# Waiting for gathered states by tile, storing the last unit by tile, and placing the carry product between head sums

### What does this kernel compute?

```python
for hop in range(3):
    if hop == 0:
        Kj = relu(K[row] + ef)
        msg = norm[:, None, None, None] * einsum('ehi,ehj->ehij', Kj, V[row])
        M = segment_sum(msg, col, num_segments=n)
        ...
    else:
        M = segment_sum(norm[:, None, None, None] * M[row], col, num_segments=n)
        ...
    H = einsum('nhi,nhij->nhj', Q, M)
    nrm = sqrt(sum((H / sqrt_d) ** 2, axis=-1))
    H = H / maximum(1, nrm)[..., None]
    hidden = hidden + hopwise[hop + 1] * H
```

### Which lines change?

- Every tile's gather raises a semaphore of its own (a ring of 16; the semaphores of two earlier stages are used again for it), and ScalarE waits for one tile at a time instead of for the unit's four.
- The last unit's states of hops 0 and 1 are stored in four pieces of 256 KB, each as soon as its tile is accumulated; all other units are stored as before.
- In hop 1's last unit, VectorE leaves the query products of the last two tiles until after the last accumulation.
- In hop 1, the last full group's eight head sums are split: four run before the carry product, four after it; before, all eight ran ahead of it.

```diff
-        def state_no(hop, u):
-            return 16 * EH * ((hop - 1) * len(range(u % 4, CU, 4)) + u // 4 + 1)
+        def state_no(hop, t):
+            b = t % RG
+            before = edge_rows_in(2 * AU - RI + (b - 2 * AU) % RI) if b < RI else (
+                landed(CU - 1, b - RI, RT, 16 * EH) if b < RI + RT else 0)
+            return before + 16 * ((hop - 1) * len(range(b, T, RG)) + t // RG + 1)
+        def states_kept(b):
+            return landed(CU - 1, b, 3) + (16 * (EH - 1) if b == LAST % 3 else 0)
...
                 u = g - D0
-                if 0 <= u < CU:
+                if 0 <= u < LAST:
                     sync.wait_ge(acc_h, EH * (u + 1))
                     sync.dma_start(by_slot(d_m[1])[:, u * EH:(u + 1) * EH, :], acch[u % 3][:, :, :]).then_inc(m1_kept[u % 3], 16)
+                if u == LAST:
+                    for k in range(EH):
+                        t = u * EH + k
+                        sync.wait_ge(acc_h, t + 1)
+                        sync.dma_start(by_slot(d_m[1])[:, t:t + 1, :], acch[u % 3][:, k:k + 1, :]).then_inc(m1_kept[u % 3], 16)
...
-                            bounds_check=top_m, oob_is_err=False).then_inc(state_in[u % 4], 16)
+                            bounds_check=top_m, oob_is_err=False).then_inc(tile_in[t % RG], 16)
...
-                        act.wait_ge(state_in[u % 4], state_no(hop, u))
                         for k in range(EH):
                             t = u * EH + k
+                            act.wait_ge(tile_in[t % RG], state_no(hop, t))
                             wait(act, multiplied, (hop - 1) * T + t - len(pw) + 1)
...
+            def head_sum(hop, m, r):
+                ph, k = (phd if hop == 1 else phx)[m % 2], group_of(m)
+                part = pr[m % 2][:, 0:k, :].rearrange("p t (h i j) -> p (t h) i j", h=HEADS, i=HD)[:, :, r, :]
+                ins = ten.matmul(ph[:, 0:k * D].rearrange("p (c j) -> p c j", j=HD), ident[:, :], part,
+                                 start=(r == 0), stop=(r == HD - 1))
+                if r == HD - 1:
+                    ins.then_inc(headed, 1)
+            def carry_state():
+                ten.wait_ge(acc_h, T)
+                ten.matmul(bank[7][:, :], carry[:, :], acch[LAST % 3][:, EH - 1, :], start=True,
+                           stop=True).then_inc(carried, 1)
...
-                    if hop == 1 and u == CU - 1:
-                        ten.wait_ge(acc_h, T)
-                        ten.matmul(bank[7][:, :], carry[:, :], acch[(CU - 1) % 3][:, EH - 1, :], start=True,
-                                   stop=True).then_inc(carried, 1)
+                    if hop == 1 and u == LAST:
+                        carry_state()
+                        for r in range(HD // 2, HD):
+                            head_sum(1, GROUPS - 2, r)
...
-                        for r in range(HD):
...
+                        for r in range(HD // 2 if hop == 1 and m == GROUPS - 2 else HD):
+                            head_sum(hop, m, r)
...
-                            vec.tensor_tensor(ihj(pr[m % 2][:, u % 2 * EH + k, :]), ihj(pw[t % len(pw)][:, :]),
-                                              over_j(Q[:, t, :]), ALU.mult).then_inc(multiplied, 1)
+                            if hop == 2 or u < LAST or k < EH - 2:
+                                by_query(hop, t)
+                        if hop == 1 and u == LAST:
+                            for k in range(EH - 2, EH):
+                                by_query(hop, u * EH + k)
```

More of the change, by code:

```diff
@@ L51 @@
 R1E = 6
+RG = 16
+LAST = CU - 1
 E1, E2 = 2 * HT, 2 * HT + 2 * EH
@@ L325, in gnn @@
                                                                              "prep_v", "prep_a"))
-        consts_set, flags_set, mats_set, masks_set, tail_set, tail_kept = (
-            sem(n) for n in ("consts_set", "flags_set", "mats_set", "masks_set", "tail_set", "tail_kept"))
-        edge_in = sems("edge_in", RI)
+        consts_set, flags_set, mats_set, masks_in, tail_set, tail_kept = (
+            sem(n) for n in ("consts_set", "flags_set", "mats_set", "masks_then_end_rows_in", "tail_set", "tail_kept"))
+        tile_in = sems("tile_in", RG)
+        edge_in, row_in = tile_in[0:RI], tile_in[RI:RI + RT]
         squared_e, squared_d, squared2_e, squared2_d = (sem(n) for n in ("squared_e", "squared_d", "squared2_e", "squared2_d"))
@@ L332, in gnn @@
         v_own, a_own = sem("vec_steps"), sem("act_steps")
-        endr_in = sem("endr_in")
         srow_in, drow_in = sems("srow_in", 3), sems("drow_in", 3)
@@ L345, in gnn @@
                              "copied2_d", "mm3_d", "res_d"))
-        row_in, th_in, ef_in = sems("row_in", RT), sems("th_in", 3), sems("ef_in", 3)
+        th_in, ef_in = sems("th_in", 3), sems("ef_in", 3)
         turned_z, copied_z, kv_z, q_mm, k_done, v_done, q_done = (
@@ L351, in gnn @@
         carried, crow_set, put, got = sem("carried"), sem("crow_set"), sem("put"), sem("got")
-        mg_zero, state_in = sem("mg_zero"), sems("state_in", 4)
+        mg_zero = sem("mg_zero")
         weighted, multiplied, headed, acc_h, g_done, masked, summed_x = (
@@ L441, in _ @@
             for to, what in ((endc[:, :, :], ends_col), (mask[:, :, :, :], masks)):
-                sync.dma_start(to, what).then_inc(masks_set, 16)
+                sync.dma_start(to, what).then_inc(masks_in, 16)
             for g in range(END + 1):
@@ L460, in _ @@
                         for k, row in enumerate((0, VE - 1)):
-                            sync.dma_start(endr[:, 2 * c + k, :], ag[row:row + 1, c * HALF:(c + 1) * HALF, :]).then_inc(endr_in, 16)
+                            sync.dma_start(endr[:, 2 * c + k, :], ag[row:row + 1, c * HALF:(c + 1) * HALF, :]).then_inc(masks_in, 16)
                 if g == B0 + 4:
@@ L497, in _ @@
                 u = g - C0 - 2
-                if 0 <= u < CU:
+                if 0 <= u < LAST:
                     sync.wait_ge(acc_z, EH * (u + 1))
                     sync.dma_start(by_slot(d_m[0])[:, u * EH:(u + 1) * EH, :], accz[u % 3][:, :, :]).then_inc(m0_kept[u % 3], 16)
+                if u == LAST:
+                    for k in range(EH):
+                        t = u * EH + k
+                        sync.wait_ge(acc_z, t + 1)
+                        sync.dma_start(by_slot(d_m[0])[:, t:t + 1, :], accz[u % 3][:, k:k + 1, :]).then_inc(m0_kept[u % 3], 16)
                 u = g - D0
-                if 0 <= u < CU:
+                if 0 <= u < LAST:
                     sync.wait_ge(acc_h, EH * (u + 1))
                     sync.dma_start(by_slot(d_m[1])[:, u * EH:(u + 1) * EH, :], acch[u % 3][:, :, :]).then_inc(m1_kept[u % 3], 16)
+                if u == LAST:
+                    for k in range(EH):
+                        t = u * EH + k
+                        sync.wait_ge(acc_h, t + 1)
+                        sync.dma_start(by_slot(d_m[1])[:, t:t + 1, :], acch[u % 3][:, k:k + 1, :]).then_inc(m1_kept[u % 3], 16)
                 for hop, start in ((1, D0), (2, E0)):
@@ L516, in _ @@
                     for b in range(3):
-                        sync.wait_ge(m1_kept[b], landed(CU - 1, b, 3))
+                        sync.wait_ge(m1_kept[b], states_kept(b))
                 if f is not None and 0 <= f + 2 < CU:
@@ L562, in _ @@
                 for b in range(3):
-                    pool.wait_ge(kept[b], landed(CU - 1, b, 3))
+                    pool.wait_ge(kept[b], states_kept(b))
                 if hop == 1:
@@ L973, in _ @@
                         i, k = (hop - 1) * GROUPS + m, group_of(m)
-                        ph = phd[m % 2] if hop == 1 else phx[m % 2]
                         ten.wait_ge(multiplied, (hop - 1) * T + 2 * EH * m + k)
@@ L1107, in prep_tiles @@
             def prep_tiles():
-                vec.wait_ge(masks_set, 32)
+                vec.wait_ge(masks_in, 32)
                 for c in range(2):
@@ L1166, in join, with by_query @@
                                          ALU.mult, ALU.add).then_inc(acc_z, 1)
+            def by_query(hop, t):
+                u, pw = t // EH, pwd if hop == 1 else pwx
+                vec.tensor_tensor(ihj(pr[u // 2 % 2][:, u % 2 * EH + t % EH, :]), ihj(pw[t % len(pw)][:, :]),
+                                  over_j(Q[:, t, :]), ALU.mult).then_inc(multiplied, 1)
             def each_row(q):
@@ L1287, in _ @@
                     vec.wait_ge(fixes, 1)
-                    vec.wait_ge(endr_in, 64)
+                    vec.wait_ge(masks_in, 32 + 64)
                     vec.tensor_tensor(fixs[:, :, :], pfl[0:HALF, 0:4 * D].rearrange("p (k f) -> p k f", f=D), endr[:, :, :],
@@ L1350, in _ @@
                     for b in range(3):
-                        vec.wait_ge(m0_kept[b], landed(CU - 1, b, 3))
+                        vec.wait_ge(m0_kept[b], states_kept(b))
                     own.add(vec.memset(acch[2][:, EH - 1, :], 0.0))
```

### What did one profiled run look like?

One profiled execution on the slowest core, in us unless ns is written; L12 is line 12 of the kernel. 1 busy time (PEld: TensorE's weight loads), 2 busy tenths in 40 slices (PEclk: granted clock), 3 DMA queues, 4 the chain that ended last, 5 costly groups with the idle time before them and its releaser, 6 DMA issues. The chain is left out here.

```text
span 1678.5 us, 21574 instructions
## 1 busy us (share of the span) xinstructions
PE 1293.5 (77%) x5794; PEld 791.8 (47%) x5794; DVE 1434.1 (85%) x2664; ACT 1009.5 (60%) x2692; POOL 1204.0 (72%) x1185
## 2 busy tenths in 40 slices
PE   3888888898899758887846777774777999777771
PEld 3666666666666535555522333332333444455551
DVE  6889988899999849999988999994556887899991
ACT  4998998699999835555534555553555655233330
POOL 7777777777775077777727777774777777777776
PEclk9999998999999878889867989987999999888885
DMA  5465544466666459999966888884354455466640
GB/s 134 104 129 118 128 127 114 134 162 169 163 163 149 111 145 336 332 318 330 332 227 243 297 303 310 304 301 153 96 160 143 143 149 148 130 179 175 170 134 16
DMA packets 281214, 313.80 MB, mean 187 GB/s; under 512 B 169009, under 2 KB 198569, under 8 KB 268550
## 3 DMA queue, kind: packets, MB, share of 16 engines
q1 hardware_dynamic: 224166, 246.39, 47.3%
q0 software_dynamic: 56928, 66.04, 15.5%
HBM read 214.54 MB, written 161.32 MB: 224 GB/s over the span
## 5 line engine op out<-in xcount | busy, mean ns | idle before, releaser
L981 PE MATMUL bank<-product,ident 128*128 128x512 f32 (+1 forms) x800 | 384.1, 637 | 136.4 <-DVE product L1373 136.4
L578 POOL DMA_INDIRECT state<-state_hop,slot_of_src x392 | 398.0, 1015 | 125.9 <-issue 108.1
L751 ACT ACTIVATE bank<-state,norm 128x512 f32<-128x512 f32 x392 | 251.1, 679 | 256.0 <-DMA state<-state_hop,slot_of_src 223.5
L1373 DVE TENSOR_TENSOR product<-bank,queries 128x512 f32<-128x512 f32 x392 | 261.0, 686 | 91.1 <-ACT bank L751 89.6
L981 PEld LDWEIGHTS bank<-product,ident 128*128 128x128 f32 x800 | 161.2, 207 | 357.6 <-issue 184.2
L554 POOL DMA_INDIRECT row_of_src<-node_rows,pos_int x196 | 195.7, 998 | 114.7 <-issue 57.6
L540 POOL DMA_INDIRECT x_edges<-in_x,dst_tiles x196 | 211.3, 1078 | 61.8 <-issue 58.5
L540 POOL DMA_INDIRECT x_edges<-in_x,src_tiles x196 | 199.1, 1016 | 62.6 <-issue 55.7
L594 POOL DMA_INDIRECT out<-rows,dst_out x196 | 193.6, 988 | 59.8 <-issue 57.6
L1371 DVE SCALAR_TENSOR_TENSOR acc<-acc,same_as_before,bank 128x512 f32<-128x512 f32 x196 | 144.9, 739 | 15.8 <-ACT bank L751 15.1
L1165 DVE SCALAR_TENSOR_TENSOR acc<-acc,same_as_before,bank 128x512 f32<-128x512 f32 x196 | 144.4, 737 | 0.0
(11 more groups left out here) (220 smaller groups left out, 2746.1 us busy)
## 6 DMA issues: line engine op xcount, KB each, us to landing
state_hop<-acc SPq DMA_DIRECT2D x98, 1024.0 KB, 4.6
x_nodes<-in_x SPq DMA_DIRECT2D x49, 256.0 KB, 4.1
src_row<-in_src_row SPq DMA_DIRECT2D x49, 256.0 KB, 3.7
out<-out_rows SPq DMA_DIRECT2D x49, 256.0 KB, 4.2
dst_row<-in_dst_row SPq DMA_DIRECT2D x49, 256.0 KB, 3.8
kv_rows<-kv SPq DMA_DIRECT2D x49, 256.0 KB
gg<-head_sums SPq DMA_DIRECT2D x98, 128.0 KB
kv_back<-kv_rows SPq DMA_DIRECT2D x49, 256.0 KB
```

Source lines behind the costliest of these rows:

```text
L578: pool.indirect_dma_start(out=mg[u % 4][:, k, :], out_offset=None, in_=d_m[hop - 1], in_offset=bass.IndirectOffsetOnAxis(ap=sidx[:, t:t + ...
L751: act.activation(pw[t % len(pw)][:, :], mg[u % 4][:, k, :], ACT.Copy, scale=wn12[:, t:t + 1]).then_inc(weighted, 1)
L981: ins = ten.matmul(ph[:, 0:k * D].rearrange("p (c j) -> p c j", j=HD), ident[:, :], part, start=(r == 0), stop=(r == HD - 1))
L1373: vec.tensor_tensor(ihj(pr[m % 2][:, u % 2 * EH + k, :]), ihj(pw[t % len(pw)][:, :]), over_j(Q[:, t, :]), ALU.mult).then_inc(multiplied, 1)
```

### How fast was the old version?

| what | value |
| --- | --- |
| median of 3 runs | 1678.81 us (1677.08 to 1679.23) |
| span of the profiled execution | 1678.5 us |
| busy: DVE, PE, POOL, ACT | 85%, 77%, 72%, 60% |
| state gathers (L578), 392 | 398.0 us busy, 1015 ns each, idle before them 125.9 us (108.1 of it issue) |
| scatters to `out` (L594), 196 | 193.6 us busy, 988 ns each, idle before them 59.8 us (57.6 of it issue) |
| POOL between 1140 and 1420 us, idle before state gathers | issue 56.4 us (185 times, longest 0.3), ScalarE 3.0 us (10 times, longest 0.3), landing of the carry rows 3.7 us |
| POOL from 1415 us on, idle before scatters | issue 57.6 us (189 times, longest 0.3), landing of earlier scatters 2.1 us (7 times, longest 0.3) |
| store of a unit of states, 1 MB, issue to landing | 4.6 us median of 98; 3.8 us for the one issued at the end of hop 0 |

### Did it help?

Faster: a run takes 0.54% less time than it did.

The changed kernel takes 1670.93 us (median of 12 runs, 1669.26 to 1678.68); the kernel before, timed beside it in 12 runs, 1681.12 us. The ratio is 0.9946, with a 95% interval of 0.9933 to 0.9959: 0.54% faster, which is 9.1 us of 1681.12 (6.9 to 11.3). The median of the kernel before is 2.3 us higher here than in its first three runs (1678.81).

A forecast was written before the change was run, and what follows sets the result against it. GpSimd was taken to bound the kernel from 875 us on. Gains of 6.0 to 6.7 us between hops 1 and 2 and 0.56 between 0 and 1 were summed as 6.5 off 1678.8: 1672.3 us, range 1669.0 to 1676.0.

The forecast's parts named there:

- GpSimd sets the time, so only its pauses count: From 875 us to the end: GpSimd's indirect DMAs follow at 0.3 us gaps; only its two pauses between hops can shrink.
- VectorE does the tiles as they come: End of hop 1: last accumulation starts some 0.75 us after the last tile lands, ending near 1137.85 instead of 1142.00.
- Half the head sums: TensorE, end of hop 1: half the sums should be over by the last accumulation's end, so the carry product follows at once.
- From product to copy 1.06 us, to the scatter 1.42 more: Between hops 1 and 2: 1.06 us from carry product to ScalarE's copy, then 1.42 to GpSimd's scatter, giving 1140.4.
- The 256 KB store lands in about 3 us: Last store of hop 1: estimated below the 3.8 us of 1 MB, so the scatter starts by 1141.1.
- Between hops 0 and 1, 0.56 us: Hop 0's end: without waiting for the store, GpSimd's scatter would begin at 869.60 instead of 870.16.
- The way to no gain: Hop 2: new pacing doubles the 5 us of stretched gathers and the small store lands as late as the large; 1678.2 us.

The follow-up runs named there:

- a kernel that differs only in hop 2: The changed kernel with ScalarE waiting for all four tiles of a unit again in hop 2 alone; ratio to the kernel before 0.9956 (0.9940 to 0.9972).

### Why was the prediction right, and where a size was off?

The main cause of the gain is that VectorE finishes hop 1 sooner after the last gather. ScalarE takes each tile when it has landed, instead of four at a time, so VectorE begins sooner on the last units, and the last accumulation ends 6.96 us after the last gather's start, not 10.84. GpSimd's pause between the hops, from the start of hop 1's last gather to that of hop 2's first, fell from 21.19 to 15.60 us. With waits by unit put back into the changed kernel the accumulation ended at 10.84 us again and the pause was 19.92 us; the ratio to the kernel before rose from 0.9946 to 0.9969, 3.9 us, with intervals that just overlap. With the waits by tile (and their semaphores) as the only change to the kernel before, the accumulation ended at 7.57 us, and the ratio was 0.9964.

- *GpSimd sets the time, so only its pauses count.* Right: its gaps in either hop stayed at 0.3 us, and with the waits by tile hop 1's gathers took 255.30 us against 255.94, the steady part as good as unchanged.
- *VectorE does the tiles as they come, starts the last accumulation 0.75 us after the last landing, and ends it near 6.7 us after the last gather's start.* The end is right to 0.3 us, but two errors cancel in it, which is luck. The last tile landed 4.0 us after its gather's start, not 5.2 as before the change, and the accumulation ended 2.9 us after that landing, not 1.5: three of the unit's four tiles landed within 0.7 us of one another, so VectorE had all three still to do.
- *Half the head sums (four of the eight identity products) are over by then, so the carry product, TensorE's product of the last tile's states, follows at once.* This step failed: in the profiled execution the product waited 1.16 us for them. TensorE's granted clock fell to 0.50 within the first microsecond of the four sums, and they took 5.40 us. In a kernel that differs only in hop 2 they ran at 1.00 throughout, took 3.70 us, and the wait was 0.05. With waits by unit or whole stores put back they took 5.40 us again, and the wait was 1.26 and 1.28. Half of the 7.13 us that the eight sums took in the profile before would have been over in time; the eight sums one group earlier took 8.71 us in the same profile.
- *From product to copy 1.06 us, to the scatter 1.42 more.* Measured 1.06 and 1.41.
- *The 256 KB store lands in about 3 us, sooner than 1 MB.* The four pieces took 2.6 us in the median and the last one 2.1, and it was not the last to arrive. With whole stores put back the scatter waited for the store, and the pause was 16.21 us.
- *Between hops 0 and 1, 0.56 us.* From the end of the accumulation to the scatter 3.60 us instead of 4.14: 0.54.
- *The way to no gain, more stretched gathers in hop 2.* It did not come: hop 2's gathers took 258.94 us after 261.41 before. That is no effect of the waits either, as kernels with waits by unit in hop 2 show 258.85 to 261.41 and kernels with waits by tile 258.94 to 261.41. (Its time of 1678.2 us comes out only if the 0.56 us between hops 0 and 1 are kept, which a small store that lands as late as the large one would have cost too.)

The prediction's terms add up to 6.5 to 7.2 us, and it took the lower end without a reason. Its 6.5 us stand beside 6.1 us in the two profiles (5.59 in the pause and 0.54 at hop 0's end) and beside 9.1 us in the timed runs (6.9 to 11.3), so the timed gain is larger than forecast. That the forecast time, 1672.3 us, lies within 1.4 us of the measured 1670.93 is in part luck: it was counted from 1678.8 us, and the kernel before took 1681.12 beside the changed one.

A term that may have been too small is the wait of the carry product in the old order. It was 2.60 us in the one profile of the kernel before. In the four profiles with all eight sums ahead of the product it was 2.60 us twice and 4.30 us twice. One of them is a kernel in the old order with only the semaphores arranged as in the change: it had 4.30 us and a pause of 22.74, and took the same time as the kernel before within its interval (0.9978 to 1.0005). Measured against that pause the change takes off 7.1 us, with hop 0's end 7.7, which lies inside the timed interval. How often the old order waits the longer time is not shown; the remaining 1.4 us of the central figure is within the uncertainty, and a small gain by the semaphores themselves is not excluded.

The other parts add less. With the carry product and the query products back in their old places the pause was 17.49 us, 1.9 above the changed kernel's, and the ratio 0.9961. The split stores are worth 0.6 us there and 0.5 at hop 0's end. The ratios of these kernels overlap with the changed kernel's, so these sizes rest on the profiles.

### What carries over to other kernels?

Where one engine's queue is the limit and must stop between two stages, count from the last thing it issued to the first of the next stage, link by link, and shorten the links: here finer waits took 3.3 to 3.9 us off the first link, by the kernels that one compares, and the order on TensorE and the store's size gave the rest. Finer waits did nothing for the steady part, where the gathers set the pace. A link read from one profile can be off by its own spread: the wait behind eight head sums was 2.60 us or 4.30, and the profile before the change held a warning, with eight sums at 7.13 us and at 8.71 in neighbouring groups.

### What did the runs show of the hardware?

TensorE's granted clock decides the length of a link of the path between the hops. In the changed kernel the four sums ahead of the carry product began at a granted clock of 1.00, fell to 0.50 within the first microsecond, came back to 1.00 near their end and took 5.40 us, after 3.85 us idle; in the kernel that differs only in hop 2 they took 3.70 us at 1.00, after 1.55 us idle. Eight sums took 7.13 us at 1.00 in the kernel before and 8.83 us at a mean of 0.80 with the waits by tile alone, 1.7 us more, although TensorE had been idle about as long ahead of them (2.14 and 2.40 us): the same order of work can fall on either side. The Trainium skill, "TensorE: Matmul & The Clock Gate", section "Part 1: The HAM clock gate", names two states of the clock, of which the throttled one is the default, and says that activity releases it. The traces agree: these stretches show 1.00 and 0.50 alone, and the clock came back to 1.00 while the sums went on.

How long TensorE is idle ahead of a group of sums hangs on the group before it as well: 3.85 us after a group that took 7.13 us in the changed kernel, 1.55 us after one that took 9.99 in the kernel that differs only in hop 2. The idle time by itself does not tell how the next group will run: that group of 7.13 us in the changed kernel ran at 1.00 throughout, after 3.67 us idle.

The start of hop 1's first gather lay between 875.0 and 881.4 us in the eight profiles, ahead of anything that the change moves except 0.5 us. Comparing whole spans of single executions could have hidden a 6 us change; comparing the pause did not.
